# Group norm moved to one VectorE slot, the drain of layer 1 reordered, weights issued behind image 0

### What is the reference?

```python
x = x + L0(_gn(x))        # layer 0, and the same of the transposed image, which is twice the same per pixel
x = x + L1(_gn(x))        # layer 1

# L0, per pixel over 128 channels
t = _ln(t, ln0_g, ln0_b)
y1 = _ln(t, ln1_g, ln1_b)
t = t + (sigmoid(y1) * y1) @ W_out.T
y2 = _ln(t, ln2_g, ln2_b)
wht = y2 @ W_whiten.T
k = square(relu(wht @ W_key.T))              # 512 wide
t = t + sigmoid(wht @ W_recep.T) * (k @ W_value.T)

# L1, per pixel, 64 wide
q, k, v = Wq @ x, Wk @ x, Wv @ x
num = exp(B) @ (exp(k) * v)
den = exp(B) @ exp(k)
out = Wm @ (q * (num / den))
```

### What does the change do?

- Image 0 is loaded in 17 transfers: tile 0 alone, 15 pairs, tile 31 alone. The weights of the late group are issued by SyncE behind these, no longer by ScalarE beside them.
- In the first tiles (n up to 2) VectorE adds t1 in the next step, behind the moments of the second norm. In steps 3 and 4 ScalarE does silu before the scaled pixels.
- The parts of the group norm of layer 0's steps stand in one place of VectorE's step, its product goes to bank 2 and comes in TensorE's next step.
- In the drain of layer 1 the last `o` has a tile of its own (`e_swap`), ScalarE's copies of the last pair stand ahead of the scaled pixels, and TensorE's pieces of layer 0 are spread anew over the last slots.

```diff
--- before.py
+++ after.py
@@ -59,7 +59,7 @@
...
 CHUNK = PIXELS // CHUNKS
-FIRST = 16
+FIRST = (0, *range(1, TILES, 2), TILES)
 LAG = 5
@@ -146,7 +146,7 @@
...
         first_k, first_v = (k_bank, bank[0]), (v_bank, bank[1])
-        first_loaded = sems(" ".join(f"first_loaded{i}" for i in range(FIRST)))
+        first_loaded = sems(" ".join(f"first_loaded{i}" for i in range(len(FIRST) - 1)))
         early_loaded, late_loaded, x_loaded, stored = sems("early_loaded late_loaded x_loaded stored")
@@ -202,6 +202,14 @@
...
             return xs[:, at:at + TILE]
+        def late_t1(n):
+            return n <= 2
+        def filling(g):
+            return g in (3, 4)
         def frozen_at(g, t):
@@ -251,11 +259,17 @@
...
             def first_load(i):
-                at = slice(i * PIXELS // FIRST, (i + 1) * PIXELS // FIRST)
+                at = slice(FIRST[i] * TILE, FIRST[i + 1] * TILE)
                 sp.dma_start(xs[:, at], x[0, :, at]).then_inc(first_loaded[i], 16)
-            for i in range(FIRST):
+            def weight(dst, src):
+                sp.dma_start(dst, src).then_inc(late_loaded, 16)
+            for i in range(len(FIRST) - 1):
                 first_load(i)
+            for dst, src in ((out_t, w_out_t), (qkv_t, w_qkv_t), (wm_t, w_m_t)):
+                weight(dst[:, :], src)
+            weight(value_t[:, :].rearrange("p (j c) -> p j c", j=HJ), w_value_t.rearrange("(j p) c -> p j c", p=C))
             def columns(b, i):
@@ -270,7 +284,7 @@
...
                 sp.dma_start(out[b, :, bass.ts(i, CHUNK)], columns(b, i)).then_inc(stored, 16)
-            sp.wait_ge(first_loaded[FIRST - 1], 16)
+            sp.wait_ge(first_loaded[-1], 16)
             load(1, 0)
@@ -392,8 +406,6 @@
...
                     wait(pe, silu_ready, g - 2)
-                    if norm_at(g, 1):
-                        small_free(*norm_at(g, 1))
                     wait(pe, normed_ready[1], g - 1)
@@ -406,6 +418,8 @@
...
                     turned_t1(g)
+                    if norm_at(g, 1):
+                        group_norm(*norm_at(g, 1), bank[2])
                     keys(n4, 0)
@@ -420,6 +434,8 @@
...
                     wait(pe, t1_ready, n2)
+                    if norm_at(g, 1):
+                        small_free(*norm_at(g, 1))
                     wait(pe, silu_ready, n2 + 1)
@@ -437,9 +453,6 @@
...
                     values(n4, 0)
-                if norm_at(g, 0):
-                    group_norm(*norm_at(g, 0))
-
             def project(dst, which, b, p, swap):
@@ -498,7 +511,7 @@
...
                         half = slice(h * IC, (h + 1) * IC)
-                        one(banks[h][:, :], wm_t[half, :], o[half, :]).then_inc(ob_done, 1)
+                        one(banks[h][:, :], wm_t[half, :], (e_swap if p == pairs - 1 else o)[half, :]).then_inc(ob_done, 1)
                 def denominator(p):
@@ -572,21 +585,21 @@
...
                             values(g - 4, 0)
-                            values(g - 4, 1)
+                    elif p == pairs + 1:
+                        need(rec_ready, pairs)
+                        last_product(p - 3, (bank[7], bank[2]))
+                        if more:
                             need(ys_ready, (PAIRS - 3) * 2 + 1, 2)
...
                             first_back(g + 1)
-                    elif p == pairs + 1:
-                        need(rec_ready, pairs)
-                        last_product(p - 3, (bank[7], bank[2]))
-                        if more:
-                            need(ratio_ready, PAIRS)
-                            turned_t1(g + 1)
-                            values(g - 4, 2)
+                            values(g - 4, 1)
                     elif more:
...
                         last_product(p - 3, (bank[4], bank[7]))
+                        need(ratio_ready, PAIRS)
+                        turned_t1(g + 1)
+                        values(g - 4, 2)
                     else:
@@ -605,10 +618,6 @@
...
                 weight(dst[:, :], src, early_loaded)
-            for dst, src in ((out_t, w_out_t), (qkv_t, w_qkv_t), (wm_t, w_m_t)):
-                weight(dst[:, :], src, late_loaded)
-            weight(value_t[:, :].rearrange("p (j c) -> p j c", j=HJ), w_value_t.rearrange("(j p) c -> p j c", p=C),
-                   late_loaded)
             act.wait_ge(early_loaded, EARLY)
@@ -685,9 +694,11 @@
...
                     relu(n4, 1)
+                    if filling(g):
+                        silu(n2)
                     if on(g, 1):
                         scaled(n1)
-                    if on(g, 2):
+                    if on(g, 2) and not filling(g):
                         silu(n2)
@@ -766,13 +777,13 @@
...
                     relu(g - 3, 0)
-                    silu(g - 1)
                     for h in range(2):
...
                         copy(pairs - 2, h, ys[h][:, :], (bank[7], bank[2])[h][:, :])
-                    scaled(g)
+                    silu(g - 1)
                     for h in range(2):
                         copy(pairs - 1, h, e[h][:, :], (bank[4], bank[7])[h][:, :])
+                    scaled(g)
                 else:
@@ -928,8 +939,8 @@
...
             for t in range(TILES):
-                if t % (TILES // FIRST) == 0:
-                    dve.wait_ge(first_loaded[t * FIRST // TILES], 16)
+                if t in FIRST:
+                    dve.wait_ge(first_loaded[FIRST.index(t)], 16)
                 v.bn_stats(gn_in[:, t * 6:(t + 1) * 6], xs[:, t * TILE:(t + 1) * TILE]).then_inc(in_stats, 1)
@@ -991,6 +1002,14 @@
...
                 last.then_inc(moment_ready[i], 1)
+            def t1_of(n):
+                if 0 <= n < ALL:
+                    wait(dve, tback_done, n)
+                    wait(dve, normed_ready[2], n)
+                    wait(dve, w_done, n + 1)
+                    v.tensor_tensor(t1[:, :], bank[2][:, :], t0[n % 2][:, :], ALU.add).then_inc(t1_ready, 1)
             def third_stats(n):
@@ -1027,8 +1046,8 @@
...
                     moments(1, n2)
-                if norm_at(g, 1):
-                    group_norm(*norm_at(g, 1), 1)
+                if late_t1(n3):
+                    t1_of(n3)
                 if not behind:
@@ -1052,9 +1071,9 @@
...
                     stats_taken(*norm_at(g, 0))
-                for part in (0, 2):
+                for part in range(3):
                     if norm_at(g, part):
-                        group_norm(*norm_at(g, part), part)
+                        group_norm(*norm_at(g, part), part, bank[2])
                 if on(g, 5):
@@ -1069,11 +1088,8 @@
...
                     halves_of(1, n1, t0[n1 % 2])
-                if on(g, 2):
-                    wait(dve, tback_done, n2)
-                    wait(dve, normed_ready[2], n2)
-                    wait(dve, w_done, n2 + 1)
-                    v.tensor_tensor(t1[:, :], bank[2][:, :], t0[n2 % 2][:, :], ALU.add).then_inc(t1_ready, 1)
+                if not late_t1(n2):
+                    t1_of(n2)
                 if starts_layer_1(g):
@@ -1091,11 +1107,13 @@
                 def output(p):
-                    q = v_bank if p == pairs else q_bank
-                    need(ob_done, (p - 1) * 2, 2)
+                    q, to = (v_bank, e_swap) if p == pairs else (q_bank, o)
+                    need(ob_done, (min(p, pairs - 1) - 1) * 2, 2)
+                    if p == pairs:
+                        need(ev_ready, pairs)
                     need(qb_done, p)
                     need(ratio_ready, p)
-                    v.scalar_tensor_tensor(out=o[:, :], in0=q[:, :], scalar=bias_qkv[(p - 1) // PAIRS][:, 0:1],
+                    v.scalar_tensor_tensor(out=to[:, :], in0=q[:, :], scalar=bias_qkv[(p - 1) // PAIRS][:, 0:1],
                                            in1=ratio[p % 2][:, :], op0=ALU.add, op1=ALU.mult).then_inc(o_ready, 1)
```

### What does the profiler show before the change?

The page is one execution under the profiler, slowest core; times in us unless marked ns, Lnnn a source line. Parts: engine busy times, 40 slices in busy tenths (PEclk is TensorE's granted clock), DMA queues, the critical chain, the costliest instruction groups (busy, mean ns, idle before and its releaser), DMA issues.

```text
span 1620.6 us, 28896 instructions
## 1 busy us (share of the span) xinstructions
PE 1563.0 (96%) x7630; PEld 963.3 (59%) x7630; DVE 1419.1 (88%) x4713; ACT 1415.8 (87%) x2968; POOL 1359.7 (84%) x1620
## 2 busy tenths in 40 slices
PE   1799999999999999999999999999999999999998
PEld 1577777776226777767523777776777777762222
DVE  6689999988898999988898999998888888859998
ACT  2799999999788999999887999999999999977875
POOL 0699999899678999999777999999999999966776
PEclk9999999999999999999999999999999999999999
DMA  8400000000252000000045100000000000001223
GB/s 299 146 1 1 1 1 1 1 1 1 95 217 105 1 1 1 1 1 1 1 164 200 53 1 1 1 1 2 1 1 1 1 1 1 1 1 53 115 119 130
DMA packets 13071, 70.13 MB, mean 43 GB/s; under 512 B 1648, under 2 KB 3056, under 8 KB 6000
## 3 DMA queue, kind: packets, MB, share of 16 engines
q1 hardware_dynamic: 10944, 67.11, 10.9%
q10 hardware_dynamic: 1968, 1.19, 0.2%
HBM read 34.74 MB, written 33.55 MB: 42 GB/s over the span
## 4 chain that ended last, share of the span: by engine, by line
PE 92%; DVE 2%; ACT 2%; DMA 1%; POOL 1%; issue 1%; SPq 0%; DVEq 0%; POOLq 0%; ACTq 0%
PE bank L374 27%; PE bank L317 25%; PE bank L321 14%; PE bank L363 9%; PE bank L364 9%; PE bank L365 9%; DMA xs<-x 1%; DVE rec L1108 1%; ACT e_swap L748 0%; ACT u L670 0%; DVE halves L980 0%; SPq L255 0%; ACT normed L640 0%; POOL ev_swap L904 0%; ACT kk L661 0%
## 5 line engine op out<-in xcount | busy, mean ns | idle before, releaser
L803 POOL TENSOR_TENSOR kk<-kk 128x512 f32<-128x512 f32 x512 | 532.6, 1040 | 54.4 <-ACT kk L661 54.1
L374 PE MATMUL bank<-kk,value_t 128*128 128x512 f32 x1024 | 522.8, 594 | 0.0
L661 ACT ACTIVATE kk<-bank,bias_kr 128x512 f32<-128x512 f32 x512 | 336.2, 681 | 4.9 <-PE bank L365 4.8
L363 PE MATMUL bank<-z_hi,wkr_hi 128*128 128x512 f32 x640 | 324.5, 507 | 4.1 <-ACT e L734 2.9
L364 PE MATMUL bank<-z_hi,wkr_lo 128*128 128x512 f32 x640 | 252.5, 395 | 0.0
L365 PE MATMUL bank<-z_lo,wkr_hi 128*128 128x512 f32 x640 | 251.8, 393 | 0.0
L1108 DVE RECIPROCAL rec<-bank 128x512 f32<-128x512 f32 x64 | 214.8, 3356 | 20.3 <-PE bank L317 19.9
L831 POOL TENSOR_TENSOR rstd<-moment,minus_half 128x8 f32<-128x8 f32 x124 | 203.0, 1637 | 23.1 <-DVE moment L991 22.7
L640 ACT ACTIVATE normed<-t,shift,rstd 128x128 f32<-128x128 f32 x512 | 211.8, 505 | 2.5 <-POOL shift L846 2.5
L1061 DVE SCALAR_TENSOR_TENSOR bank<-th,bank 128x512 f32<-128x512 f32 x128 | 89.1, 696 | 123.6 <-PE bank L374 123.6
L321 PEld LDWEIGHTS bank<-cst,normed 128*128 128x128 f32 x1024 | 127.5, 141 | 92.2 <-issue 70.8
(11 more groups left out here) (100 smaller groups left out, 3138.3 us busy)
## 6 DMA issues: line engine op xcount, KB each, us to landing
out<-xs SPq DMA_DIRECT2D x30, 1024.0 KB, 3.9
xs<-x SPq DMA_DIRECT2D x24, 1024.0 KB, 4.8
xs<-x SPq DMA_DIRECT2D x16, 512.0 KB, 11.8
out<-xs SPq DMA_DIRECT2D x2, 512.0 KB, 2.8
out<-xs SPq DMA_DIRECT2D x4, 256.0 KB, 2.3
key_t<-w_key_t ACTq DMA_DIRECT2D x1, 256.0 KB, 8.2
value_t<-w_value_t ACTq DMA_DIRECT2D x1, 256.0 KB, 18.9
cst<-consts ACTq DMA_DIRECT2D x1, 135.5 KB, 11.0
```

Source lines behind the costliest of these rows:

```text
L363: mm(dst, wkr_hi[:, w], z_hi[:, :], start=True, stop=False)
L374: mm(bank[5][:, :], value_t[:, piece(j)], kk[:, j * TILE:(j + 1) * TILE], start=(j == 0), stop=(j == HJ - 1)).then_inc(v_done, 1)
L661: f(kk[:, j * TILE:(j + 1) * TILE], bank[3 + j % 2][:, :], ACT.Relu, bias=bias_kr[:, j:j + 1]).then_inc(relu_ready, 1)
L803: tt(k, k, k, ALU.mult).then_inc(k_ready, 1)
```

### What were the times without the change?

| | |
|---|---|
| median of 3 runs | 1622.26 us (1622.15 to 1622.49) |
| the profiled execution, and its span | 1622.42 us, span 1620.6 us |
| TensorE matmul busy, of the span | 1563.0 us, 96% |
| VectorE, ScalarE, GpSimd busy | 1419.1, 1415.8, 1359.7 us |
| TensorE busy between 0 and 31 us | 5.40 us |
| TensorE busy between 31 and 44, 44 and 56, 56 and 68 us | 2.20, 6.86, 9.80 us |
| TensorE busy between 75 and 400 us (layer 0) | 325.00 us |
| TensorE busy between 486 and 500 us (drain of the first layer 1) | 12.39 us |
| TensorE busy between 1600 and 1621 us (the end) | 13.33 us |
| mean granted TensorE clock | 0.999 |

### What was predicted before the run?

TensorE was taken to set the time, so only its idle time could be won: 1.2 + 2.2 + 2.0 + 0.6 = 6.0 us of 1622.26, giving 1616.3 us, range 1612.5 to 1620.3.

### Did it help?

New time over old: 0.9953, so close to no change.

The changed kernel took 1615.01 us (median of 5, 1614.06 to 1615.27) against 1622.33 us, a ratio of 0.9953 with a 95% interval of 0.9942 to 0.9964: 7.3 us less. The profiled execution took 1615.27 us, with a span of 1613.5 us against 1620.6.

What follows compares the result with a forecast made beforehand.

Steps and rivals of the forecast that it cites:

- Drains: In two drains of layer 1, the last o and a late copy no longer hold TensorE: 2.0 us of gain.
- Group norm: Group norm gathered in one slot of VectorE's step: worth nothing, as TensorE was busy for 325.00 of 325 us.
- Load: At the start, first transfer of one tile, late weights behind the image: statistics of image 0 end 1.2 us earlier.
- Fill: Steps 3 to 5: second norm's moments freed of t1's addition, norm and silu earlier: 2.2 us of gain that stays.
- End: At the kernel's end, the last o need not wait for the products before it: 0.6 us of gain.
- a refill starved by later pixels: Behind each layer 1, pixels turned later starve the refill; with the bank 2 stalls, 1624 us.
- six stalls of 1 us at bank 2: Group norm's product on bank 2 stalls TensorE at six places by about 1 us each; with the starved refill, 1624 us.

### Why was the prediction right in sum and wrong in its terms?

The prediction was 1616.3 us, from a load that ends 1.2 us earlier, 2.2 us in the fill, 2.0 in two drains, 0.6 at the end, and nothing from the group norm. The measured 1615.01 us lie in its range, but four of its five terms missed. The drains and the group norms gave 4.6 us more than it said, the fill and the end 3.8 us less; that the sum came within 1.3 us is luck.

The profiled span got 7.15 us shorter, and most of that comes from two places where VectorE had kept the other engines waiting. In the two drains of layer 1 (the last pairs of tiles of an image, between which layer 0 starts again) GpSimd waits 1.84 us less for VectorE's moments, which gives 3.6 us. At six group norms 3.0 us are won: about half because VectorE no longer waits for TensorE at the head of its step, and the rest because TensorE's product, its bank and its wait for VectorE moved too. The load gave 1.3 us.

**Drains: right that they shorten, wrong in what holds them, and mis-sized.** The prediction said that TensorE waits for a copy that ScalarE makes behind the scaled pixels, 2.9 us in two drains, and counted 2.0 us. With the copies moved ahead alone, that wait left TensorE's list and the kernel took 1622.35 us against 1622.55: nothing. The length of a drain is set by GpSimd, which works with no gap over 0.15 us from its power for the scaled pixels until 26 us later; that power waited 2.7 us for VectorE's moments, behind a last `o` that could not be written until TensorE's products had read the old one. With a tile of its own for the last `o` alone the wait fell to 0.5 us and the kernel took 1618.88 us against 1622.30, 1.7 us for each drain. TensorE's new order alone, which has those products earlier, gave 1.1 us for each, as the copies were then late. With all three, 1.8 us. The wait that the prediction read off was real, but it was the end of a chain that had another master: when the copy came early, TensorE waited some steps later for ScalarE's norm, which came behind GpSimd's work.

**Group norm: the step that failed.** "TensorE was busy for 325.00 of 325 us, so nothing that the other engines save there can show." Six norms gave 2.96 us. The two steps of layer 0 at a norm took together 0.71 us more than two of the usual 9.56 us, and 0.21 us more in the changed kernel. At the head of its step VectorE had waited for TensorE's small product, aggregated, and so brought everything behind it 0.70 us late; GpSimd's power, ScalarE's silu and TensorE's product for it followed. The full busy share could not show this, as the ends of the products are modelled: starts that stood 0.39 us apart instead of 0.23 count as busy. With VectorE's slot alone moved the kernel took 1620.81 us against 1622.55, and its profile has 1.56 us won from before the first norm to behind the last: about half of the 2.96. In that kernel TensorE then waited for the aggregation, which now came later: its next turn started 0.10 or 0.11 us after the aggregation ended at all six norms, mostly 0.2 us later than usual behind its value product. In the changed kernel the product has another bank and that wait comes later, and this delay is gone. So the traces account for the other half; a kernel with the product's place or bank alone was not run.

**Load: right.** 1.2 us were expected, and the statistics of image 0 ended at 27.62 us instead of 28.97, 1.35 earlier. They also started 1.37 us earlier, at 3.70 instead of 5.07 us. Over all profiles they ended at 28.45 to 28.97 us in the five kernels with the old load and at 27.57 to 27.65 in the three with the new one, so 0.8 to 1.4 us. In the kernel before the chain of waits ran over transfers until 25.14 us; in the changed one it runs over VectorE's statistics alone from 15.49 us on. A kernel with the new load alone was not run. The 32 statistics took some 20.8 us without their waits, not the 21.8 that the prediction had, which its sum does not use. VectorE's waits for image 0 fell from 8.2 us in 12 waits to 6.9 in 6:

```profile
  DMA xs<-x: 6.9, 6
```

The late weights landed last at 27.9 us, before the norm of image 0 was done at 30.8.

**Fill: mechanism right, mis-sized, and then lost in three of five executions.** 2.2 us were expected, as silu comes earlier. It does: in the changed kernel the second silu started at 50.85 us instead of 54.38, 3.53 earlier, of which 1.35 are the load's. But of the 2.2 us only 0.8 were left in the first steady step of TensorE, in the profile of the changed kernel with the last `o` back in the shared tile: from the end of the statistics to that step it took 52.27 us, and 53.07 to 53.10 in the six profiles with the old fill. The third norm of the next tile did not come earlier with the silu:

```profile
62.66 1.65 ACT L649 ACTIVATE normed<-t,shift,rstd 128x128 f32<-128x128 f32 x4 [0.32 <-POOL shift L857]
...
64.46 0.63 PE L335 MATMUL bank<-cst,normed 128*128 128x128 f32 x4 [1.28 <-ACT normed L649]
```

And in the profiled execution of the changed kernel it came to 0.4 us of loss (1.35 won by the load, 0.94 left at the first steady step). The stretches of the two profiles in the fill (PE busy, PEld, DVE, ACT, POOL, then the granted clock), the changed kernel's first:

```profile
50.00:54.00 4.00, 2.67 (x12) 2.20 (x12) 1.54 (x5) 2.92 (x8) 2.90 (x4) 0.68 0.52 162
54.00:58.00 4.00, 2.95 (x13) 2.35 (x13) 3.49 (x16) 2.26 (x6) 1.83 (x4) 0.50 0.54 193
58.00:62.00 4.00, 4.00 (x12) 3.28 (x13) 2.80 (x17) 2.78 (x7) 2.63 (x3) 0.54 0.55 225
```

and the one with the shared `o`, whose fill is the same:

```profile
54.00:58.00 4.00, 2.86 (x14) 2.16 (x12) 3.41 (x15) 2.25 (x5) 1.91 (x4) 1.00 0.48 170
58.00:62.00 4.00, 3.96 (x22) 3.32 (x23) 2.88 (x17) 3.91 (x11) 2.56 (x2) 1.00 0.51 180
```

Between 58 and 62 us the first ran 12 products without a pause, nearly all at the lower level, 1.2 GHz, and the other 22 at 2.4. A product of 512 columns starts 0.42 us behind the one before it at the lower level and 0.23 at the upper. The difference at the first steady step is 1.27 us. The 5 runs of the changed kernel follow it: mean granted clock 0.999 with 1614.06 and 1614.15 us, 0.996 or 0.997 with 1615.01, 1615.26 and 1615.27. With the fill put back, four runs at 0.998 or 0.999 took 1614.99 to 1615.12 us. So the new fill is worth 0.8 to 1.0 us while the clock stays up and nothing in the median of these runs. Whether it makes the fall more frequent is open, since the kernel before has it too (0.996 in 4 of 19 runs, with spans of 1621.1 to 1621.7 us instead of 1620.4 to 1620.9). A fall that ended by 60.3 us, as in three profiles with the old fill, cost nothing measurable: those three are among the 53.07 to 53.10 us.

**End: the wait went, the time did not show in the profiles.** 0.6 us were expected, for a last `o` that need not wait. From the last `o` but one to the last addition it did get 0.60 us shorter, 4.69 instead of 5.29. But from the last addition to the end of the span it is 2.70 us in the kernel before and 3.88 in the changed one: the last four stores land 0.8 to 1.0 us apart, at 1610.5, 1611.5, 1612.3 and 1613.1 us, where in the kernel before they landed 0.6 us apart. Two things are in this. A last `o` in a tile of its own makes the stretch 0.4 to 0.6 us longer in the profiles, about as much as it saves: 3.88 us against 3.28 with the `o` shared again, and 3.24 against 2.64 to 2.86 in the kernels without the other changes. And with the `o` shared or not, the changed kernel's stretch is some 0.6 us longer than without its other parts. That part goes with stores that land more slowly, and their closer issue is not the reason: with the `o` shared again the stores are issued as far apart as in the kernel before, and the last ones land 0.8 to 1.1 us apart; with the tile alone they are issued closer together and land 0.7 us apart. All three profiles with the new load show the slow landings and none of the five with the old load does, among them those with VectorE's slot, ScalarE's order and TensorE's order alone. The load was not run alone, so whether it is the cause stays open. Open too is what the last `o`'s own tile is worth in the time: at a mean clock of 0.999 the changed kernel took 1614.06 and 1614.15 us, and with the `o` shared again 1614.35 to 1615.01.

The side in which the prediction saw its danger, a refill starved by later pixels and six stalls of 1 us at bank 2, did not show: those six places are where 3.0 us were won, and TensorE's list has no wait for the pixels behind a drain.

### What carries over to other kernels?

Before a wait at the end of a chain is priced, look which engine works without a pause behind it. Here the wait that set the time was the last idle stretch of that engine, GpSimd's 2.7 us, and not the one that TensorE, the busiest, has listed. A full busy share of an engine whose ends are modelled proves nothing about hidden waits; compare the starts of the same instruction from step to step, and a step that is longer than its neighbours shows them. An operation that happens only twice in 32 steps still belongs where the engines downstream have slack: with its wait at the head of a step it held up everything behind it by 0.70 us. And when it moves, move the waits of the engine that needs its result or its bank too, since moving one end alone gave only half.

### What did the runs show of the hardware that was not expected?

- TensorE's clock fell again after it had risen once, in the fill. In the profiled execution of the changed kernel it was at the upper level from 48.0 us, at the lower from 51.5 us, and at the upper again from 61.7 us to the end of the work; ahead of the fall TensorE had stood idle for 1.6 us, from 48.5 to 50.1. Of the six profiles with the old fill three have such a fall too, after a first rise at 49.1 to 50.1 us, and in the other three the clock rose once, at 57.8 or 58.1 us, and stayed. The falls in those three lasted until 59.4 to 60.3 us and cost no time that the first steady step shows. The granted clock reads 1.00 ahead of its first recorded change, but four transposes of 128 columns took 1.1 us there and 0.63 at 65.3 us: it was the lower level. The Trainium skill, page "TensorE: Matmul & The Clock Gate", Part 1, says that "the default state is throttled, and activity releases the throttle", and that the same kernel varies from run to run in it; the traces agree: the first rise lies between 49.1 and 58.1 us in kernels whose fill is the same.
- The transfers of two tiles of image 0 landed 1.5 us apart (17.48, 19.04, 20.53, 22.07 us) while ScalarE's queue carried weights beside them, and 1.28 us apart (16.75, 18.03, 19.31, 20.59 us) with the late weights behind them, which by their 512 KB each is an estimate of 345 and 410 GB/s for the image alone.
- Issuing from SyncE's queue took 1.1 to 3.1 us for each of the late weights, issued behind 17 transfers at 11.4 us, against 0.4 to 0.8 us for the first ones. The last of these weights landed at 27.9 us, while image 0 was still in its norm, which was done at 30.8.
